# Down projections as three rounded products, with the gating on GpSimd, in a retention and mixture-of-experts kernel

### What does this kernel compute?

```python
x = x + _L0_attn_ref(_layernorm(x, axis=-1), ...)
x = x + _L0_ffn_ref(_layernorm(x, axis=-1), ...)

def _L0_ffn_ref(x, gate_w, up_w, up_b, down_w, down_b, sh_up_w, sh_up_b, sh_down_w, sh_down_b):
    b, s, d = x.shape
    xf = x.reshape(-1, d)
    shared = jax.nn.silu(x @ sh_up_w + sh_up_b) @ sh_down_w + sh_down_b
    scores = jax.nn.softmax(xf @ gate_w.T, axis=-1)
    topk_w, topk_i = jax.lax.top_k(scores, TOP_K)
    topk_w = topk_w / (topk_w.sum(axis=-1, keepdims=True) + 1e-20)
    comb = (jax.nn.one_hot(topk_i, NUM_EXPERTS, dtype=xf.dtype) * topk_w[..., None]).sum(axis=1)
    h = jax.nn.silu(jnp.einsum('nd,edh->neh', xf, up_w) + up_b)
    ye = jnp.einsum('neh,ehd->ned', h, down_w) + down_b
    y = jnp.einsum('ned,ne->nd', ye, comb).reshape(b, s, d)
    return y + shared
```

### What does the change do?

For groups 0 to 2 the weighted product is made on GpSimd, ScalarE copies it to float32r (the high part), VectorE subtracts to get the low part, and the down projection is three float32r matmuls. The down weights are split in the same way once, on ScalarE and GpSimd. The ring of weighted products goes from four buffers to two, the halves have three, and HB goes from nine buffers to a ring of six. The results are written over X instead of a buffer of their own, W shares memory with HB and CR with YM, and the rotary tables have four buffers instead of six. The orders of all engines' programs are new, and so is the choice of PSUM banks (PLACE).

```diff
-RING = 4
+RING = 2
+HALVES = 3
+HIDDEN = 6
 SLOTS = 4
-TABLES = 6
+TABLES = 4
...
+        DWH = sb("DWH", [P, (E + 1) * P], F32R)
+        DWL = sb("DWL", [P, (E + 1) * P], F32R)
...
-        HB = sb("HB", [P, E + 1, GC])
+        HB = sb("HB", [P, HIDDEN, GC])
         HG = sb("HG", [P, RING, GC])
+        HGH = sb("HGH", [P, HALVES, GC], F32R)
+        HGL = sb("HGL", [P, HALVES, GC], F32R)
...
+        def hb(g, k):
+            return HB[:, (g * (E + 1) + k) % HIDDEN, :]
+
+        def product_of(g, k):
+
+            return HG[:, (g * E + k - 1) % RING, :] if k else hb(g, 0)
...
             widen(0)
             widen(1)
+            widen(2)
             store(0)
-            widen(2)
             store(1)
...
+            def low_down():
+                pool.wait_ge(dw_hi.sem, 1)
+                pool.tensor_tensor(DWL[:, :], DW[:, :], DWH[:, :].bitcast(F32), ALU.subtract).then_inc(dw_lo.sem, 1)
+
+            def gating(g, k):
+                if k % 2:
+                    pool.wait_ge(wide[(k - 1) // 2].sem, 16 * (g + 1))
+                pool.wait_ge(hid.sem, hid.at(g, k))
+                n = g * E + k - 1
+                if n >= RING:
+                    pool.wait_ge(low.sem, low.at((n - RING) // E, (n - RING) % E + 1))
+                pool.tensor_tensor(product_of(g, k), CB[:, k - 1, :], hb(g, k), ALU.mult).then_inc(gated.sem, 1)
...
+            gating(0, 1)
+            gating(0, 2)
+            rms(3, 0)
+            gating(0, 3)
+            gating(0, 4)
+            normalize_out(3, 0)
+            gating(0, 5)
+            gating(0, 6)
             rstd2(2, 1)
-            rms(3, 0)
-            normalize_out(3, 0)
+            gating(0, 7)
+            gating(0, 8)
             rms(3, 1)
+            gating(1, 1)
+            gating(1, 2)
             normalize_out(3, 1)
             rstd2(3, 0)
...
             rstd2(3, 1)
...
+            def high_h(g, k):
+                n = g * (E + 1) + k
+                if k:
+                    act.wait_ge(gated.sem, gated.at(g, k - 1))
+                else:
+                    act.wait_ge(hid.sem, hid.at(g, 0))
+                if n >= HALVES:
+                    act.wait_ge(down.sem, n - HALVES + 1)
+                act.copy(HGH[:, n % HALVES, :], product_of(g, k)).then_inc(high.sem, 1)
+
+            def split_down():
+                act.wait_ge(ld_dn.sem, 16)
+                act.copy(DWH[:, :], DW[:, :]).then_inc(dw_hi.sem, 1)
...
-            def gating(g, k):
-                if k % 2:
-                    dve.wait_ge(wide[(k - 1) // 2].sem, 16 * (g + 1))
-                dve.wait_ge(hid.sem, hid.at(g, k))
-                if k > RING:
-                    dve.wait_ge(down.sem, down.at(g, k - RING))
-                elif g:
-                    dve.wait_ge(down.sem, down.at(g - 1, k + E - RING))
-                dve.tensor_tensor(HG[:, k % RING, :], CB[:, k - 1, :], HB[:, k, :], ALU.mult).then_inc(gated.sem, 1)
+            def low_h(g, k):
+                n = g * (E + 1) + k
+                dve.wait_ge(high.sem, high.at(g, k))
+                dve.tensor_tensor(HGL[:, n % HALVES, :], product_of(g, k), HGH[:, n % HALVES, :].bitcast(F32),
+                                  ALU.subtract).then_inc(low.sem, 1)
...
             def down_proj(g, k):
                 e = expert(g, k)
...
-                    pe.wait_ge(gated.sem, gated.at(g, k - 1))
+                n = g * (E + 1) + k
+                w = slice(e * P, (e + 1) * P)
+                pe.wait_ge(low.sem, low.at(g, k))
+                if n == 0:
+                    pe.wait_ge(dw_lo.sem, 1)
...
-                pe.matmul(place("down_proj", g), DW[:, e * P:(e + 1) * P], HB[:, 0, :] if k == 0 else HG[:, k % RING, :], start=(k == 0),
-                          stop=(k == E)).then_inc(down.sem, 1)
+                product(place("down_proj", g), (DWH[:, w], DWL[:, w]), (HGH[:, n % HALVES], HGL[:, n % HALVES]), k == 0,
+                        k == E).then_inc(down.sem, 1)
...
```

More of the change, by code:

```diff
@@ L458, in _ @@
             rstd1(0)
+            low_x(1)
             square_eps(0, 0)
-            low_x(1)
             rstd1(1)
+            low_x(2)
             square_eps(0, 1)
-            low_x(2)
+            rstd1(2)
             fold_norm()
             low_x(3)
-            rstd1(2)
             low_experts()
+            rstd1(3)
             rms(0, 0)
+            square_eps(1, 0)
             normalize_out(0, 0)
-            square_eps(1, 0)
             low_x(4)
-            rstd1(3)
-            rstd1(4)
+            low_down()
             square_eps(1, 1)
             rms(0, 1)
+            rstd1(4)
             normalize_out(0, 1)
@@ L484, in _ @@
             normalize_out(1, 1)
-            rstd2(1, 0)
             rms(2, 0)
+            normalize_out(2, 0)
             square_eps(3, 0)
-            normalize_out(2, 0)
             rstd2(1, 1)
+            square_eps(3, 1)
+            rms(2, 1)
             rstd2(2, 0)
-            rms(2, 1)
             normalize_out(2, 1)
-            square_eps(3, 1)
+            gating(0, 1)
[6 more added lines that the diff above has]
+            gating(0, 6)
             rstd2(2, 1)
-            rms(3, 0)
-            normalize_out(3, 0)
+            gating(0, 7)
+            gating(0, 8)
             rms(3, 1)
+            gating(1, 1)
+            gating(1, 2)
             normalize_out(3, 1)
             rstd2(3, 0)
+            gating(1, 3)
+            gating(1, 4)
+            gating(1, 5)
+            gating(1, 6)
             rstd2(3, 1)
+            gating(1, 7)
+            gating(1, 8)
+            gating(2, 1)
+            gating(2, 2)
+            gating(2, 3)
+            gating(2, 4)
+            gating(2, 5)
+            gating(2, 6)
+            gating(2, 7)
+            gating(2, 8)
         @block.scalar
@@ L563, in hidden @@
                 act.wait_ge(up.sem, up.at(g, k))
-                if g and k:
-                    act.wait_ge(gated.sem, gated.at(g - 1, k - 1))
-                elif g:
-                    act.wait_ge(down.sem, down.at(g - 1, 0))
-                act.activation(HB[:, k, :], place("up_proj", g, k), ACT.Silu, bias=UB[:, e:e + 1]).then_inc(hid.sem, 1)
+                if g * (E + 1) + k >= HIDDEN:
+                    g_, k_ = divmod(g * (E + 1) + k - HIDDEN, E + 1)
+                    if g_ == LAST:
+                        act.wait_ge(down.sem, down.at(g_, k_))
+                    elif k_:
+                        act.wait_ge(gated.sem, gated.at(g_, k_ - 1))
+                    else:
+                        act.wait_ge(low.sem, low.at(g_, 0))
+                act.activation(hb(g, k), place("up_proj", g, k), ACT.Silu, bias=UB[:, e:e + 1]).then_inc(hid.sem, 1)
+            def high_h(g, k):
+                n = g * (E + 1) + k
+                if k:
+                    act.wait_ge(gated.sem, gated.at(g, k - 1))
+                else:
+                    act.wait_ge(hid.sem, hid.at(g, 0))
[5 more added lines that the diff above has]
+                act.copy(DWH[:, :], DW[:, :]).then_inc(dw_hi.sem, 1)
             def exps(g):
@@ L645, in _ @@
             transposed_out(0, 1)
-            gates(2, 1)
+            gates(3, 0)
             x2_hi(0, 0)
-            gates(3, 0)
             qk_sb(2, 0)
             squares(1, 1)
+            qk_sb(2, 1)
             transposed_out(1, 0)
-            qk_sb(2, 1)
+            qk_sb(3, 0)
             gates(3, 1)
             x2_hi(0, 1)
-            transposed_out(1, 1)
+            values(3, 1)
+            squares(2, 0)
+            qk_sb(3, 1)
             hidden(0, 0)
-            squares(2, 0)
+            exps(0)
+            high_h(0, 0)
             hidden(0, 1)
             hidden(0, 2)
+            transposed_out(1, 1)
             hidden(0, 3)
-            qk_sb(3, 0)
-            qk_sb(3, 1)
             x2_hi(1, 0)
+            squares(2, 1)
             transposed_out(2, 0)
-            exps(0)
+            comb_sb(0)
+            comb_rows(0)
             hidden(0, 4)
+            squares(3, 0)
             x2_hi(1, 1)
@@ L670, in _ @@
             hidden(0, 7)
-            squares(2, 1)
-            comb_rows(0)
-            comb_sb(0)
+            high_h(0, 1)
+            high_h(0, 2)
+            squares(3, 1)
+            transposed_out(2, 1)
+            exps(1)
             hidden(0, 8)
-            exps(1)
-            values(3, 1)
+            x2_norm(2, 0)
+            high_h(0, 3)
             hidden(1, 0)
-            transposed_out(2, 1)
-            squares(3, 0)
-            x2_norm(2, 0)
+            high_h(0, 4)
@@ L681, in _ @@
+            x2_hi(2, 0)
             hidden(1, 1)
+            comb_rows(1)
+            comb_sb(1)
             hidden(1, 2)
-            x2_hi(2, 0)
-            comb_sb(1)
-            comb_rows(1)
+            high_h(0, 5)
+            high_h(0, 6)
+            hidden(1, 3)
+            transposed_out(3, 0)
             x2_norm(2, 1)
+            high_h(0, 7)
             x2_hi(2, 1)
```

(398 more changed lines are left out.)

207 lines of the change are left out of this document (57 added, 150 removed), and 52 rows, old and new, of the table PLACE.

### What did one profiled run look like?

The page is one execution under the profiler, slowest core; times in us unless marked ns, Lnnn a source line. Parts: engine busy times, 40 slices in busy tenths (PEclk is TensorE's granted clock), DMA queues, the critical chain, the costliest instruction groups (busy, mean ns, idle before and its releaser), DMA issues.

```text
span 134.4 us, 3547 instructions
## 1 busy us (share of the span) xinstructions
PE 127.1 (95%) x1341; PEld 100.3 (75%) x1341; DVE 103.0 (77%) x314; ACT 68.9 (51%) x136; POOL 50.1 (37%) x78
## 2 busy tenths in 40 slices
PE   5999979999999999999999999999996999999990
PEld 5898968899888888886885495778542844898980
DVE  2499999999958998999998949930524993698961
ACT  3469675773745374656475235897141015627230
POOL 6676967896828348006501625200000051000000
PEclk9999999999999999999999999999999999999997
DMA  4999970000000000000690185000159420000005
GB/s 105 318 371 376 329 277 7 0 7 0 7 0 5 0 0 5 0 5 7 247 375 6 72 334 228 0 0 0 48 135 339 185 78 7 0 0 2 0 5 156
DMA packets 9893, 13.58 MB, mean 101 GB/s; under 512 B 1378, under 2 KB 7036, under 8 KB 9876
## 3 DMA queue, kind: packets, MB, share of 16 engines
q1 hardware_dynamic: 9172, 12.82, 27.4%
q10 hardware_dynamic: 704, 0.52, 1.2%
HBM read 12.25 MB, written 1.10 MB: 99 GB/s over the span
## 4 chain that ended last, share of the span: by engine, by line
PE 80%; DVE 9%; DMA 4%; issue 2%; SPq 1%; POOL 0%; DVEq 0%; ACT 0%; POOLq 0%
PE bM L1287 6%; PE bU L1109 6%; PE bA L1194 6%; PE bU L1287 5%; PE bU L1111 5%; PE bU L1110 5%; PE bU L1213 3%; PE bA L1162 3%; DMA CB<-scratch 3%; PE bU L1154 2%; PE bA L1101 2%; PE bA L1188 2%; DVE RB L761 2%; PE bA L1263 2%; DVE QKR L767 2%
## 5 line engine op out<-in xcount | busy, mean ns | idle before, releaser
L907 DVE TENSOR_TENSOR HG<-CB,HB 128x512 f32<-128x512 f32 x24 | 15.9, 686 | 5.4 <-DMA CB<-scratch 4.2
L423 POOL TENSOR_TENSOR RR<-SS,NHALF 128x8 f32<-128x8 f32 x8 | 13.7, 1719 | 13.2 <-DVE SS L795 13.2
L437 POOL TENSOR_SCALAR VE<-MV 128x2 f32<-128x2 f32 x8 | 2.1, 266 | 40.8 <-DVE MV L820 40.8
L568 ACT ACTIVATE HB<-bU,UB 128x512 f32<-128x512 f32 x19 | 12.8, 687 | 7.8 <-PE bU L1111 4.0
L775 DVE TENSOR_TENSOR SC<-bA,MASK 128x512 f32<-128x512 f32 x16 | 10.3, 682 | 0.2
L1109 PE MATMUL bU<-WH,XH 128*128 128x256 f32 x30 | 9.8, 325 | 0.2 <-POOL XL L418 0.2
L1194 PE MATMUL bA<-V,SC 128*64 128x64 f32 x256 | 9.2, 225 | 0.0
L553 ACT ACTIVATE XN<-X,NM,RS 128x128 f32<-128x128 f32 x8 | 3.5, 485 | 10.4 <-DVE NM L834 10.4
L1287 PE MATMUL bU<-HG,DW 128*128 128x512 f32 x16 | 7.5, 599 | 1.3 <-DVE HG L907 1.3
L1194 PEld LDWEIGHTS bA<-V,SC 128*64 128x64 f32 x256 | 8.1, 138 | 0.6
L430 POOL TENSOR_TENSOR OG<-OGR,RR 128x512 f32<-128x512 f32 x8 | 8.3, 1042 | 0.5
(11 more groups left out here) (248 smaller groups left out, 357.6 us busy)
## 6 DMA issues: line engine op xcount, KB each, us to landing
CB<-scratch SPq DMA_DIRECT2D x12, 512.0 KB, 5.5
ROT<-rotary_tables SPq DMA_DIRECT2D x8, 256.0 KB, 4.6
X<-x SPq DMA_DIRECT2D x8, 128.0 KB, 4.7
out<-OUT SPq DMA_DIRECT2D x7, 128.0 KB, 1.9
CB<-xt SPq DMA_DIRECT2D x3, 256.0 KB, 4.8
UW<-upw SPq DMA_DIRECT2D x1, 576.0 KB, 4.7
DW<-dnw SPq DMA_DIRECT2D x1, 576.0 KB, 4.6
W<-wqkvg ACTq DMA_DIRECT2D x3, 128.0 KB, 3.3
```

What stands on the lines that cost most here:

```text
L423: pool.tensor_tensor(RR[:, n], SS[:, n], NHALF[:, 0:2 * H], ALU.pow).then_inc(rr.sem, 1)
L568: act.activation(HB[:, k, :], place("up_proj", g, k), ACT.Silu, bias=UB[:, e:e + 1]).then_inc(hid.sem, 1)
L907: dve.tensor_tensor(HG[:, k % RING, :], CB[:, k - 1, :], HB[:, k, :], ALU.mult).then_inc(gated.sem, 1)
```

### How long did it take before?

| | before |
|---|---|
| median of 3 runs | 136.29 us (136.29 to 137.48) |
| the profiled execution | 136.16 us, span 134.4 us |
| TensorE (PE) busy | 127.1 us, 95% |
| VectorE (DVE) busy | 103.0 us, 77% |
| ScalarE (ACT) busy | 68.9 us, 51% |
| GpSimd (POOL) busy | 50.1 us, 37% |
| chain that ended last | PE 80%, DVE 9%, DMA 4%, issue 2% |
| granted TensorE clock | 0.995 of full speed |

### Did it help?

New time over old: 1.0691, so slower.

| | before | after |
|---|---|---|
| median, us | 136.51 (136.29 to 137.48) | 146.32 (145.34 to 146.61) |
| span of the profiled execution, us | 134.4 | 144.9 |
| TensorE busy, us | 127.1 (95%) | 126.5 (87%) |
| VectorE busy, us | 103.0 | 124.2 |
| ScalarE busy, us | 68.9 | 83.3 |

The changed kernel is slower: 1.0691 of the time before, 95% interval 1.0617 to 1.0765.

What follows compares the result with a forecast made beforehand. The prediction took TensorE to set the pace from about 62 to 113 us. It summed 136.3 - 4.3 - 1.2 = 130.8 us, gave back about 0.7 us and forecast 131.5 us, range 128.5 to 136 us.

Steps and rivals of the forecast that it cites:

- Each down product falls by 0.16 us, 4.3 us in all on TensorE: Down projections on TensorE: each of 27 products, as three rounded matmuls, falls by 0.16 us, 4.3 us on the path.
- VectorE swaps 24 products for 27 subtractions of the same size, about 2 us more: VectorE's work for the down projections: 24 products give way to 27 equally large subtractions, about 2 us more.
- ScalarE, GpSimd and VectorE have room: From about 62 to 113 us: TensorE sets the pace and these three engines have time to spare.
- GpSimd's multiplication takes 1.04 us: GpSimd's 24 weighted products: each priced at 1.04 us, 25 us in all, on an engine busy for 50 of 134.
- 1.2 us come back from the earlier broadcast: Start of group 2: its weights' broadcast, asked for ahead of the first store, gives back 1.2 us of TensorE's wait.
- 0.7 us for the longer chain: Weighted products pass GpSimd, ScalarE and VectorE before TensorE, with two and three buffers: about 0.7 us given back.
- The rival named: Groups 1 and 2: memory shared with VectorE slows GpSimd's products to 1.5 us or more; about 138 us; slower-by-over-1% chance 0.13.

### Why the forecast of a faster kernel was wrong

The main cause of the measured outcome, 146.32 us against 136.51 us: the products on GpSimd and VectorE's operations with two SBUF inputs, the new subtractions most of all, stop each other for a whole instruction. With GpSimd filling buffers for the same 1.42 us an expert instead of multiplying, so that it writes but reads nothing, the kernel took 136.60 us, 9.7 us less. With the products cut to 8 of 512 columns it took 134.65 us, and with a GpSimd multiplication of unrelated tensors put behind each of those short products 148.03 us (one execution). In the timeline a subtraction of 0.68 us that starts just behind a GpSimd product takes 1.75 us and ends 0.54 us after the product does, and all eight subtractions that were stretched end 0.55 us after a product, to 0.01 us.

The page "SBUF — State Buffer" of the Trainium skill, section "Who interferes with whom", states this rule: a VectorE instruction with two SBUF inputs contends with a GpSimd instruction that reads SBUF, not with one that only writes it. The section "SBUF: two separate sides" of the same page of the Trainium skill adds that the one that starts first has the shared ports for its whole instruction, and that the other is blocked. The traces agree for operations of this size: a subtraction took 1.75 us beside a product and 0.69 us beside fills, and VectorE's masking, which takes one input from PSUM, 0.678 us after against 0.682 us before, also where it ran beside a product. They do not agree for one kind of GpSimd operation, the power of 128x8 numbers, whose inputs lie in SBUF too: it runs for 1.64 us, and a subtraction that began 0.29 us into it was not held up.

```profile
87.66 1.64 POOL L437 TENSOR_TENSOR RR<-SS,NHALF 128x8 f32<-128x8 f32 x1
```

```profile
87.95 0.69 DVE L1000 TENSOR_TENSOR HGL<-HG,HGH 128x512 fp32r<-128x512 f32 x1 [1.46 <-ACT HGH L634]
```

The forecast point by point:

- "Each down product falls by 0.16 us, 4.3 us in all on TensorE": right in size, as far as the runs show. With the new orders and the old arithmetic the kernel took 139.10 us, with the rounded products and GpSimd's work cut to 0.2 us an expert 134.65 us; the 4.45 us between them is close to 4.3 us, though the buffers and VectorE's work differ too. The spacing of the rounded matmuls in the timeline after, 0.23 us (117.71 to 117.94), gives the same 0.70 us for three. In the changed kernel the gain could not show, because TensorE no longer set the pace: between 60 and 127 us it was busy for 58.2 of 67 us, before for 52.8 of 54 us (60 to 114).
- "VectorE swaps 24 products for 27 subtractions of the same size, about 2 us more": this is the step that failed. VectorE's busy time rose by 21.2 us. The operation is 0.68 us when nothing collides, but its mean was 0.87 us, and three subtractions that take the shared expert's output had a mean of 1.29 us; against the kernel whose GpSimd filled for 1.05 us an expert that is 6 us in all. Other two-input operations were stretched with it: a 128x32 subtraction of the routing went from 0.19 to 0.71 us in the mean. With GpSimd filling for 1.42 us an expert VectorE was busy for 111.0 us, 13.2 us less. Not all of the rise is due to the products: the rotary additions grew from 0.84 to 1.34 us in the mean (4 us for eight), and kept that with the fills; the two longest ran beside GpSimd's splitting of weights. What failed is the overlap: the sum rests on "ScalarE, GpSimd and VectorE have room" and lets GpSimd and VectorE work beside each other at full speed.
- "GpSimd's multiplication takes 1.04 us": too low a row was taken. That multiplication has 8 numbers for its second operand, spread over the columns; two full operands of 128x512 took 1.27 us at the least and 1.43 us in the mean. Alone this costs little: with GpSimd at 1.42 us an expert but without reads the kernel was 1.65 us slower than at 1.05 us.
- "1.2 us come back from the earlier broadcast": the transfer did leave the chain, but no gain could be seen: the new orders with the old arithmetic were 2.9 us slower than before. What the earlier transfer gave by itself was not tested; the new orders, placing and buffers together, for which the sum had only this gain, were a loss.
- "0.7 us for the longer chain": too small even without collisions: with GpSimd at 1.42 us an expert and no reads the kernel took 136.60 us, 2 us more than with 0.2 us an expert.
- The rival named, GpSimd slowed by memory that it shares with VectorE, was the right mechanism; at 138 us it had the wrong size. It priced GpSimd's loss alone (12 us of work, half of it seen) and left out that VectorE loses more (13.2 us, against 3.8 us that the 24 products took over their shortest time of 1.27 us), and that the two losses lie on one chain behind each other: the product waits for a buffer that the subtraction frees, ScalarE for the product, the subtraction for ScalarE.

The terms together, without the collisions: 136.2 + 2.9 (orders) - 4.3 (TensorE) = 134.8 us, beside the measured 134.65 and 134.95 us. The sum fits, but it is no check of its own: it is the comparison of 139.10 with 134.65 us over again. Only the collisions were measured with GpSimd's time held fixed; the orders were measured with the old arithmetic and four product buffers.

Moving the products back to VectorE does not rescue the change: with that alone the kernel took 144.41 us (one execution), without stretched subtractions but with VectorE busy for 124.9 us.

### What carries over to other kernels?

Before work goes from VectorE to GpSimd, look at what VectorE will do beside it: if its operations take two inputs from SBUF and GpSimd's work reads SBUF, the two engines take turns, and the move frees nothing (here 124.2 us of VectorE with the products on GpSimd and 124.9 us with them on VectorE). Operations with two inputs of which one came from PSUM ran on undisturbed (the masking, 0.68 us beside products). GpSimd work that only writes is not without effect either: beside fills the two-input operations ran free, but some small copies did not (below). A minimum and a maximum of the same operation that lie far apart (0.68 and 1.76 us) are the sign to look for in a profile.

### What did the runs show of the hardware that was not expected?

- Very small VectorE operations are caught as well: in the kernel after, one on 128x2 elements has a mean of 0.715 us, against 0.154 us before, and one that began at 106.16 us, just behind a product, took 1.26 us.
- Some VectorE operations with one tensor input are held up too, and by GpSimd's fills. In the kernel whose GpSimd fills for 1.42 us an expert, three copies of 128x32 that began inside a fill took 0.53 to 0.67 us and ended at most 0.08 us after it; another round of the same copies took 0.17 to 0.18 us with no GpSimd operation beside them. The lines are from that run's timeline:

```profile
94.83 0.78 POOL L472 MEMSET JUNK<- 128x824 f32 x1
...
94.98 0.67 DVE L993 COPY CX<-CMB 128x32 f32<-128x32 f32 x1
95.07 0.60 DVE L994 CAST CX<-CMB 128x32 fp32r<-128x32 f32 x1
95.16 0.53 DVE L995 CAST CX<-CMB 128x32 fp32r<-128x32 f32 x1
```

- Early in the kernel after, two rotary additions of VectorE took 4.16 us together, where two undisturbed ones of 0.68 us would take 1.4 us. Most of it is the second, which began inside GpSimd's split of the down weights (3.10 us) and ended 0.55 us after it (31.37 against 30.82 us), as the timelines of VectorE and of GpSimd show:

```profile
27.21 4.16 DVE L865 TENSOR_TENSOR QKR<-RA,RB 128x512 f32<-128x512 f32 x2
```

```profile
27.72 3.10 POOL L462 TENSOR_TENSOR DWL<-DW,DWH 128x1152 fp32r<-128x1152 f32 x1
```

- TensorE was then busy for only 1.83 us between 30 and 34 us, and its granted clock in the next 4 us was 0.63 of full speed in the mean, so that it ran for part of them at 1.2 GHz in place of 2.4, as the windows view of the kernel after shows (each engine's busy us and count, then granted clock, DMA share, GB/s). The kernel whose GpSimd fills for 1.42 us an expert had both too (1.81 us, then 0.63), so this is no part of the 9.7 us.

```profile
30.00:34.00 4.00, 1.83 (x52) 1.31 (x49) 3.93 (x12) 1.37 (x4) 1.44 (x3) 0.95 0.01 4
34.00:38.00 4.00, 4.00 (x68) 3.63 (x61) 2.62 (x7) 0.03 (x1) 3.69 (x5) 0.63 0.00 0
38.00:42.00 4.00, 4.00 (x79) 3.59 (x76) 3.96 (x14) 2.45 (x6) 2.41 (x3) 1.00 0.02 4
```
